# Starting the expert tiles of a graph-attention and mixture-of-experts layer from a first table, before the last batch of rows is dispatched

**Profiler page.** One profiled execution on the slowest core, in us unless ns is written; L12 is line 12 of the kernel. 1 busy time (PEld: TensorE's weight loads), 2 busy tenths in 40 slices (PEclk: granted clock), 3 DMA queues, 4 the chain that ended last, 5 costly groups with the idle time before them and its releaser, 6 DMA issues.

```text
span 435.6 us, 9341 instructions
## 1 busy us (share of the span) xinstructions
PE 329.6 (76%) x2213; PEld 291.0 (67%) x2213; DVE 288.7 (66%) x1218; ACT 273.4 (63%) x891; POOL 168.9 (39%) x243
## 2 busy tenths in 40 slices
PE   0823999999989989999512301999999999999700
PEld 0722787887868777877412201999999999999700
DVE  0698935668597879695777683356666666667345
ACT  1361834779898787876853010688878788888600
POOL 4000000000000626363777662266667676666700
PEclk9975999999999998999755555799999999999955
DMA  3999979999999999958211122122222222222179
GB/s 93 395 420 421 397 278 423 424 420 421 422 420 421 420 418 415 417 198 353 92 49 44 47 71 63 44 75 68 69 73 73 70 63 73 73 62 73 42 265 319
DMA packets 34497, 97.82 MB, mean 225 GB/s; under 512 B 5922, under 2 KB 20512, under 8 KB 26016
## 3 DMA queue, kind: packets, MB, share of 16 engines
q1 hardware_dynamic: 29968, 87.94, 52.2%
q0 software_dynamic: 4496, 9.52, 6.2%
HBM read 85.29 MB, written 12.14 MB: 224 GB/s over the span
## 4 chain that ended last, share of the span: by engine, by line
PE 47%; ACT 19%; DVE 16%; issue 5%; DMA 5%; POOL 4%; SPq 2%; POOLq 0%; DVEq 0%
PE ps L664 15%; PE ps L673 15%; PE ps L558 4%; PE ps L570 3%; POOL disp L485 3%; DVE mask L978 3%; ACT xrow L814 2%; ACT te L803 2%; PE ps L525 2%; ACT L808 2%; ACT L800 2%; ACT sqj L795 2%; ACT vec L806 2%; PE ps L655 2%; DMA vraw<-in_w_gcn 2%
## 5 line engine op out<-in xcount | busy, mean ns | idle before, releaser
L558 PE MATMUL ps<-mask,g 128*128 128x512 f32 x448 | 108.0, 398 | 5.4 <-ACT mask L841 5.4
L470 POOL TENSOR_TENSOR still<-nhalf 128x1 f32<-128x1 f32 x80 | 17.8, 222 | 212.9 <-DVE slot L1312 166.4
L558 PEld LDWEIGHTS ps<-mask,g 128*128 128x128 f32 x448 | 84.0, 190 | 24.1 <-ACT mask L841 6.7
L900 ACT ACTIVATE hT<-ps,b1c 128x128 f32<-128x128 f32 x288 | 81.8, 374 | 2.9 <-PE ps L664 2.6
L664 PE MATMUL ps<-xsT,w1c 128*128 128x128 f32 x576 | 78.8, 281 | 0.0
L493 POOL DMA_INDIRECT planes<-ys,yid x72 | 73.9, 1026 | 12.1 <-issue 11.7
L485 POOL DMA_INDIRECT disp<-xrow,slot x64 | 70.8, 1107 | 18.3 <-issue 18.3
L673 PE MATMUL ps<-w2c,hT 128*128 128x128 f32 x576 | 75.8, 275 | 0.0
L978 DVE TENSOR_SCALAR mask<-raw 128x2048 fp32r<-128x2048 int32 x57 | 69.2, 1223 | 6.0 <-PE ps L558 2.7
L664 PEld LDWEIGHTS ps<-xsT,w1c 128*128 128x128 f32 x576 | 72.4, 197 | 0.2
L673 PEld LDWEIGHTS ps<-w2c,hT 128*128 128x128 f32 x576 | 69.9, 192 | 0.0
(11 more groups left out here) (223 smaller groups left out, 518.5 us busy)
## 6 DMA issues: line engine op xcount, KB each, us to landing
raw<-in_adjT SPq DMA_DIRECT2D x64, 1024.0 KB, 9.9
xs<-disp SPq DMA_DIRECT2D x72, 65.0 KB
w<-in_w SPq DMA_DIRECT2D x2, 2048.0 KB, 10.0
yplane<-planes SPq DMA_DIRECT2D x16, 256.0 KB, 5.3
x<-in_x_rows SPq DMA_DIRECT2D x4, 512.0 KB, 9.0
xT<-in_xT SPq DMA_DIRECT2D x4, 512.0 KB, 9.3
out<-x SPq DMA_DIRECT2D x8, 256.0 KB, 6.0
planes<-ys,yid POOLq DMA_INDIRECT x72
```

Of the source, the lines that this page charges most:

```text
L558: m = mmul(ps[par][:], g[:, k, HALF * h + a, :], edges[:, a], start=(h == 0 and a == 0 and k == 0), stop=(h == 1 and a == HALF - 1 and k = ...
L900: m = act.activation(hT[:, j % 4, k * P:(k + 1) * P], ps[j % 4][:, k * P:(k + 1) * P], ACT.Gelu, bias=b1c[:, j % 4, k:k + 1])
```

**Timings so far.**

| | us |
|---|---|
| median of 3 runs | 441.22 |
| lowest, highest | 438.62, 442.89 |
| the profiled execution: time | 437.33 |
| the profiled execution: span | 435.6 |
| busy in the span: PE, DVE, ACT, POOL | 329.6, 288.7, 273.4, 168.9 |

**Reference program.**

```python
def _L0_ffn_ref(x, Wg, bg, W1, b1, W2, b2):
    xf = x.reshape(-1, D)
    gate_logits = xf @ Wg + bg
    top_w, top_i = jax.lax.top_k(gate_logits, TOP_K)          # TOP_K = 2
    top_w = jax.nn.softmax(top_w, axis=-1)
    w_dense = jnp.sum(jax.nn.one_hot(top_i, E, dtype=xf.dtype) * top_w[..., None], axis=1)
    out = jnp.zeros_like(xf)
    for e in range(E):                                         # E = 8, H = 512, D = 128
        h = jax.nn.gelu(xf @ W1[e] + b1[e], approximate=False)
        out = out + w_dense[:, e:e + 1] * (h @ W2[e] + b2[e])
    return out.reshape(B, L, D)

# x: 4096 x 128 float32, adj: 4096 x 4096 int32
x = x + _L0_gnn_ref(_layernorm(x, axis=-1), adj, 1, L0_gnn_W_gcn, L0_gnn_W_att, L0_gnn_a_att)
x = x + _L0_ffn_ref(_layernorm(x, axis=-1)[None], L0_ffn_Wg, L0_ffn_bg, L0_ffn_W1, L0_ffn_b1, L0_ffn_W2, L0_ffn_b2)[0]
```

**Modification.** The first five batches are counted while the later ones are in work, and a first table gives 24 slots of tiles that these five fill wholly. These slots are loaded, and their first tiles turned, behind ACT's work on the last batch; the Gelu table is loaded after ACT's last root of the last batch, and the gate weights of that batch come from a tanh instead of an exponential and a reciprocal. The last batch's turn, gate and places are interleaved with the first slots on every engine, its dispatch stands behind four result writes on GpSimd, and the second table (47 slots) is made in pieces between slots 6 and 11. There are 71 slots instead of 72. Layer 2 reads its weights directly, by a register that TensorE loads for each slot, so DVE no longer copies them; the layer-1 bias lies beside the layer-1 weights and is copied with them. Layer 1 uses two PSUM banks instead of four, and there are eight result buffers instead of four.

```diff
 HK = H // P
+HB = H + HK
 TOP = 2
 REGION = N + P
-SLOTS = 72
+SLOTS = 71
+FIRST_SLOTS = 24
+YR = 8
+PX = 64
+COUNTED = 5
+LOOPED = 56
...
-        w1c = at("w1c", [P, 4, H], F32, MASK + 6208)[:]
-        w2c = at("w2c", [P, 4, H], F32, MASK + 14400)[:]
+        w1c = at("w1c", [P, 4, HB], F32, MASK + 6208)[:]
...
-        b1c = at("b1c", [P, 4, HK], F32, MASK + 34880)[:]
         ya = at("ya", [P, 2, D], F32, MASK + 34944)[:]
...
-            sp.wait_ge(s_padz, 1)
-            sp.wait_ge(s_pad, 1)
-            for e in range(E):
-                last = sp.value_load(padrow[0:1, e:e + 1], min_val=0, max_val=E * REGION - P)
-                sp.dma_start(disp[bass.ds(last, P), :], pad[:, e, :]).then_inc(s_pd, 16)
+            def load(s, j):
+                rb = sp.value_load(tabi[0:1, 0, bass.ds(s, 1)], min_val=0, max_val=E * REGION + (SPARE - 1) * P)
+                sp.dma_start(xs[:, j, :], disp[bass.ds(rb, P), :]).then_inc(s_xsw[j], 16)
...
+            for b in range(COUNTED):
+                sp.wait_ge(s_sc[b % XR], 16 * TOP * GB * (b // XR + 1))
             sp.wait_ge(s_spare, 16)
             sp.wait_ge(s_tab, 1)
+            sp.wait_ge(s_at, 2 * NB)
+            for s in range(FIRST_SLOTS):
+                if s >= 8:
+                    row_buffer_free(s)
+                load(s, s % 8)
+                if s == FIRST_SLOTS - E - 1:
+                    sp.wait_ge(s_padz, 1)
+                    sp.wait_ge(s_pad, 1)
+                if s >= FIRST_SLOTS - E:
+                    e = s - (FIRST_SLOTS - E)
+                    last = sp.value_load(padrow[0:1, e:e + 1], min_val=0, max_val=E * REGION - P)
+                    sp.dma_start(disp[bass.ds(last, P), :], pad[:, e, :]).then_inc(s_pd, 16)
+            sp.wait_ge(s_tab, 2)
             for i in range(XR):
                 sp.wait_ge(s_sc[i], 16 * TOP * GB * len(range(i, NB, XR)))
             sp.wait_ge(s_pd, 16 * E)
...
-            for b in range(NB):
-                if b == NB - 3:
-                    padding_rows()
+            def dispatch(b):
                 pool.wait_ge(s_sl, b + 1)
-                pass_wait(4 + b % XR, s_sp)
+                if b == NB - 1:
+                    pool.wait_ge(s_gwh, 2)
+                pass_wait(YR + b % XR, s_sp)
                 for c in range(TOP):
                     for k in range(GB):
                         i = c * GB + k
                         pool.indirect_dma_start(disp, bass.IndirectOffsetOnAxis(slot[:, b % XR, i:i + 1], axis=0),
                                                 xrow[:, b % XR, k, c, :], None).then_inc(s_sc[b % XR], 16)
...
+            def results_out(s, j):
+                pool.wait_ge(s_ys, s + 1)
+                pool.wait_ge(s_yi, s + 1)
+                pass_wait(j, s_yp)
+                pool.indirect_dma_start(planes, bass.IndirectOffsetOnAxis(yid[:, j:j + 1], axis=0),
+                                        ys[:, j, :], None).then_inc(s_yo[j], 16)
+            for b in range(COUNTED):
+                dispatch(b)
+            padding_rows()
+            for b in range(COUNTED, NB - 1):
+                dispatch(b)
+            for s in range(4):
+                results_out(s, s)
+            dispatch(NB - 1)
+            for s in range(4, FIRST_SLOTS):
+                results_out(s, s % YR)
+            with pool.Fori(FIRST_SLOTS // YR, SLOTS // YR) as o:
+                for j in range(YR):
+                    results_out(YR * o + j, j)
...
-            gate(NB - 4)
-            rows_of_sums(NB - 1, 1)
-            places(NB - 4)
-            for b in range(NB - 3, NB):
-                turn(b)
-                gate(b)
-                places(b)
...
             def layer1(s, j):
                 pe.wait_ge(s_Tc, s + 1)
                 pe.wait_ge(s_tw, s + 1)
-                if not (isinstance(s, int) and s < 4):
-                    pe.wait_ge(s_ge, s - 3)
+                if isinstance(s, int) and s < 2:
+                    pe.wait_ge(s_ev, NB)
+                else:
+                    pe.wait_ge(s_ge, s - 1)
                 for k in range(HK):
-                    m = mmul(ps[j % 4][:, k * P:(k + 1) * P], w1c[:, j % 4, k * P:(k + 1) * P], xsT[:, j % 4, :],
+                    m = mmul(ps[j % 2][:, k * P:(k + 1) * P], w1c[:, j % 4, k * P:(k + 1) * P], xsT[:, j % 4, :],
                              start=True, stop=True)
                 m.then_inc(s_L1, 1)
             def layer2(s, j):
+                e = pe.value_load(tabi[0:1, 1, bass.ds(s, 1)], min_val=0, max_val=E - 1)
                 pe.wait_ge(s_ge, s + 1)
                 if not (isinstance(s, int) and s < 2):
                     pe.wait_ge(s_ya, s - 1)
                 for k in range(HK):
-                    m = mmul(ps[5 + j % 2][:, 0:D], hT[:, j % 4, k * P:(k + 1) * P],
-                             w2c[:, j % 4, k * P:(k + 1) * P], start=(k == 0), stop=(k == HK - 1))
+                    m = mmul(result_bank(j), hT[:, j % 4, k * P:(k + 1) * P],
+                             w2[:, bass.ds(e * H + k * P, P)], start=(k == 0), stop=(k == HK - 1))
                 m.then_inc(s_L2, 1)
-            pe.wait_ge(s_w, 64)
+            l, m, n, o = NB - 1, NB - 2, NB - 3, NB - 4
+            gate(o)
+            rows_of_sums(l, 1)
+            places(o)
+            for b in (n, m):
+                turn(b)
+                gate(b)
+                places(b)
+            pe.wait_ge(s_w, 48)
             pe.wait_ge(s_tab, 1)
-            turn_rows(0, 0)
-            turn_rows(1, 1)
+            for s in range(4):
+                turn_rows(s, s)
             layer1(0, 0)
-            turn_rows(2, 2)
+            turn(l)
             layer1(1, 1)
-            turn_rows(3, 3)
+            gate(l)
+            layer1(2, 2)
+            layer2(0, 0)
+            turn_rows(4, 4)
+            layer1(3, 3)
+            places(l)
+            layer2(1, 1)
+            turn_rows(5, 5)
...
+            def gate_tanh(b):
+                act.wait_ge(s_dl, b + 1)
+                act.activation(bv[:, 24, :], bv[:, 23, :], ACT.Tanh, scale=0.5).then_inc(s_de, 1)
...
+            def weigh(s, j):
+                act.wait_ge(s_ya, s + 1)
+                if not (isinstance(s, int) and s < YR):
+                    act.wait_ge(s_yp, s - 7)
+                    act.wait_ge(s_yo[j], 2 * (s - j))
+                act.activation(ys[:, j, :], ya[:, j % 2, :], ACT.Copy, scale=xs[:, j, D:D + 1]).then_inc(s_ys, 1)
...
             gate_exp(m)
-            deviation(l)
-            gate_exp(l)
...
             copy_rows(0, 0)
             copy_rows(1, 1)
+            deviation(l)
+            act.preload_act_table(ACT.Gelu)
             gelu(0, 0)
             copy_rows(2, 2)
+            copy_rows(3, 3)
             gelu(1, 1)
-            copy_rows(3, 3)
+            gelu(2, 2)
+            copy_rows(4, 4)
+            gate_tanh(l)
+            weigh(0, 0)
...
+            def gate_halves(b):
+                st, par = Steps(v, s_gwh), b % XR
+                v.wait_ge(s_de, b + 1)
+                st.did(TS(xrow[:, par, :, 0, D], bv[:, 24, :], -0.5, 0.5, ALU.mult, ALU.add))
+                st.did(TS(xrow[:, par, :, 1, D], bv[:, 24, :], 0.5, 0.5, ALU.mult, ALU.add))
...
+            def bias_beside_weights():
+                v.wait_ge(s_gw, 48)
+                v.wait_ge(s_at, 2 * NB)
+                st.did(v.tensor_copy(w1b[:, :, H:HB], b1t[:].rearrange("p (e k) -> p e k", e=E)))
+            def tiles_of(rounding):
+                st.step(TT(cnt[:, 0, :], run[:], region0[:], ALU.subtract))
+                if rounding:
+                    st.step(TS(cnt[:, 0, :], cnt[:, 0, :], float(rounding), None, ALU.add))
+                st.step(v.tensor_copy(cnti[:, 0, :], cnt[:, 0, :]))
+                st.step(TS(cnti[:, 1, :], cnti[:, 0, :], 7, None, ALU.arith_shift_right))
+                st.step(v.tensor_copy(cnt[:, 1, :], cnti[:, 1, :]))
+            def running_tiles():
+                st.step(v.tensor_copy(cnt[:, 2, :], cnt[:, 1, :]))
+                for sh in (1, 2, 4):
+                    a, z = (2, 3) if sh != 2 else (3, 2)
+                    st.did(v.tensor_copy(cnt[:, z, 0:sh], cnt[:, a, 0:sh]))
+                    st.step(TT(cnt[:, z, sh:E], cnt[:, a, sh:E], cnt[:, a, 0:E - sh], ALU.add))
+            def experts(s0, n):
+                slots = slotno[:, 0:n].unsqueeze(2).to_broadcast([P, n, E])
+                st.step(TT(cmpb[:, 0:n, :], cnt[:, 3, :].unsqueeze(1).to_broadcast([P, n, E]), slots, ALU.is_le))
+                st.step(v.reduce_sum(tabs[:, 0, s0:s0 + n], cmpb[:, 0:n, :], AX_X))
+            def tile_rows(s0, n):
+                st.step(TT(cmpb[:, 0:n, :], cmpb[:, 0:n, :], weight[:].unsqueeze(1).to_broadcast([P, n, E]), ALU.mult))
+                st.step(v.reduce_sum(tabs[:, 1, s0:s0 + n], cmpb[:, 0:n, :], AX_X))
+                st.step(TT(tabs[:, 1, s0:s0 + n], slotno[:, 0:n], tabs[:, 1, s0:s0 + n], ALU.add))
+            def table(s0, n, done):
```

(228 more changed lines are left out.)

75 lines of the change are left out of this document (22 added, 53 removed).

**After the run.** Faster: a run takes 4.4% less time than it did.

| | before | changed |
|---|---|---|
| median of 4 runs, us | 440.36 | 420.28 |
| lowest, highest | 438.62, 442.89 | 419.15, 421.74 |
| profiled execution: time, span | 437.33, 435.6 | 420.84, 419.1 |

The ratio is 0.956, 95% interval 0.952 to 0.960: the change saves 20.1 us between the medians, and 16.5 us between the two profiled spans, because the profiled execution of the kernel before (437.33 us) was quicker than its median.

A forecast was written before the change was run, and what follows sets the result against it. Between last batch and expert tiles a serial chain, not an engine, was taken as the bound. Tile 10 ending near 283.5 instead of 298, tile saved and disturbances about cancelling, closing unchanged: 14.5 us off 441.2, 426.5 us, range 418 to 435.

The forecast's parts named there:

- The early start: Between ACT's last root and the tiles: nearly 26 us open, 2.5 us lost to first-table steps, tile 3 ending near 265.5, before 285.
- two tiles: After ACT's last root: two of the early tiles were to run at TensorE's half clock.
- The second table: DVE inside tiles 6 to 10: about 7 us of steps lose some 6 us of lead; tile 10 ends near 283.5, before 298.
- One tile fewer: Expert stage: dropping one tile saves 1.9 us.
- new disturbances: Expert stage: new disturbances of DVE and GpSimd eat about as much as the 1.9 us of the tile saved.
- The last dispatch: GpSimd's eight writes, 1.1 us each, behind tile 3's result: landed by about 281 us, before tile 24 is wanted.
- Strongest way to a loss: TensorE's register load per tile, unhidden: 0.5 us on 71 tiles gives back 35 us, about 461 us; given little chance.
- Sum: Whole kernel: 14.5 us off 441.2, giving 426.5 us; chance of faster by over 1% 0.84.
- The closing 25 us: End of the kernel: the closing 25 us were to stay unchanged.

**Why the prediction was right, and where its terms were off.**

The main cause: 24 tiles that need only the first five batches run while the last batch is gated, dispatched and put into the second table, a time in which TensorE had stood still at half clock (0.00 us busy from 255 to 265 us before, 9.84 after). With the tiles alone held back until the last dispatch, and everything else of the change kept, the kernel took 444.4 us, against 420.3 with the change and 439 to 440 before. So the early start is worth 24.2 us, and the rest of the change by itself costs 4 to 6.

- *The early start: ACT's last root 2.5 us later than before by the first table's steps, tile 3 ending near 265.5 us, a lead of about 19.5 us.* The sum is right, but two errors met in it, and that is luck. Taken as the prediction takes it, where GpSimd picks the result up, tile 3 ends at 264.4 us, before at 285.0, a lead of 20.6 us. But the root itself comes 5.0 us later (248.84 us, before 243.79), and from the root to tile 3 it takes 15.6 us, not the 19.2 that the prediction leaves. Of the 5.0 us, 3.7 are a later end of the graph layer, which the prediction didn't have (see below); from that end to the root it takes 37.4 us instead of 36.1, and in four other profiles 37.0 with the first table's steps and 36.0 to 36.2 without, so these steps cost about 1 us and not 2.5. The way from the root is shorter, at least in part because the half clock ends sooner than for "two tiles": TensorE's granted clock is 0.50 from 250 to 253 us, 0.88 from 253 to 256 and 1.00 from 255 to 265, so after the root only layer 1 of the first tile runs wholly at the lower clock, and full speed is there before the first result is out. How much of the 3.6 us that is, no run shows.
- *The second table costs some 6 us of the lead in tiles 6 to 10 (5 by the prediction's own tile times).* The mechanism was right, the size too large. VectorE's steps for it are 6.6 us, near the 7 of the prediction, and at tile 11 the lead is down by 4.9 us. But result 12 follows result 11 by only 0.85 us: TensorE had run ahead of VectorE, and only what exceeded that was lost, 3.3 us from tile 5 to tile 12 (17.3 us, before 14.0). The prediction counted VectorE's queue alone. With the table's pieces spread over twelve tiles the kernel took 416.15 us instead of 418.80, both with the paddings earlier, so 2.6 of the 3.3 us come back.
- *One tile fewer saves 1.9 us, but new disturbances eat as much.* This was the weakest step. The tiles keep their pace, 9.0 matmuls a us before and after, so the 1.9 us are kept. The disturbance that did come was not one of those named: SyncE writes eight paddings between the loads of tiles 16 to 23, each load or write holds its queue for 1.1 us or more, so the last padding lands at 298.0 us, tile 24 is turned late, and from one result to the next (tile 20 to 21) it takes 3.6 us instead of 1.9. With the paddings three tiles earlier this gap is gone and the kernel took 418.8 us.
- *The last dispatch lands by 281 us, before tile 24 is wanted.* Right as far as the profile shows: its eighth write starts on GpSimd at 275.4 us, the page of the profile gives 2.9 us from issue to landing for such a write, so it lands near 278.3 (an estimate), and SyncE's wait ahead of tile 24 ends with a padding. The prediction followed the dispatch and forgot the paddings, the other thing that tile 24 waits for.
- *Strongest way to a loss: TensorE's register load, 0.5 us a tile, 461 us.* It didn't come. With this part alone in the kernel before the ratio is 1.001 (0.997 to 1.004), and TensorE shows 0.0 us of idle time before 576 layer-2 matmuls. On VectorE the prediction read 33.6 us of idle time over 72 tiles before the change as the same kind of load. The Trainium skill, "TensorE: Matmul & The Clock Gate", section "Architectural detail: the array is 16× 32×32, not 1× 128×128", gives TensorE a queue of 64 instructions and VectorE one of 8. The profiles show the difference between the engines, but not that the queues make it; their depths no run here shows.
- *Sum: 14.5 us off.* Measured 20.1 between the medians, 16.5 between the two profiled executions. (441.2 less 14.5 is 426.7, not the 426.5 of the prediction.) The terms as the profiles correct them: 14.5, plus 1.1 for a larger lead at tile 3, plus 1.7 for the second table (3.3 instead of 5), plus 1.9 for the tile saved, less 1.7 for the paddings, is 17.5; the last result is 16.8 us earlier, and 0.7 us is spread thin. The closing 25 us stay, as forecast (25.1, before 24.8). The rest up to 20.1 is the distance of the profiled executions from the medians, 437.33 us from 440.36 before and 420.84 from 420.28 after.

The later end of the graph layer is a term that the prediction had no reason for. The changed kernel's last eviction of that layer (ACT's copy of a batch's sums out of PSUM) starts at 211.4 us and not at 207.7, in profiles in which TensorE spends more stretches at half clock there: the granted clock from 140 to 200 us is 0.89 and was 0.97. TensorE's 448 large matmuls of the layer take 8.2 us more, and 4.9 us of waits for the masks vanish in exchange. This takes 3.7 us from the lead at the first tile, which would be 24.6 otherwise. Three variants of the changed kernel show it too (209.9, 210.5 and 212.5 us), and the kernel before with direct layer-2 weights doesn't (208.4). The kernel before with gate and places in one PSUM bank, the part of the change that TensorE executes there, shows a third of it: 208.8 us, a clock of 0.94 and a ratio of 1.003 (0.999 to 1.007). Since executions of the kernel before spread over 4 to 7 us, those above 440 us with a mean granted clock of 0.854 to 0.862 and the profiled one with 0.876, it may be partly chance. It is open.

**What to carry to other kernels.**

Where a pipeline waits for a global count before it may start, look for items that are certain before the count is final: here the whole tiles of the first batches filled the wait, and that was all of the gain. What is woven into such a stretch cost here only what exceeded the lead of the engine that sets the pace (3.3 us for 6.6 us of steps), and 2.6 us of it came back when it was put in in small pieces, spread over the items. Before the hand-over to the second part, list everything that the first item of that part waits for, and each queue that carries it, not only the longest transfer.

**What the runs showed of the hardware that was not expected.**

The granted clock halves in the middle of a stream of matmuls in which the records show TensorE busy all the time. Stretches of the changed kernel in the graph layer:

```profile
core 0: us, PE busy (x) PEld busy (x) DVE busy (x) ACT busy (x) POOL busy (x), PEclk, DMA share, GB/s
159.00:165.00 6.00, 6.00 (x40) 4.85 (x39) 5.08 (x18) 4.96 (x8) 0.00 (x0) 1.00 1.02 422
165.00:171.00 6.00, 6.00 (x32) 4.66 (x30) 5.62 (x26) 3.84 (x8) 3.05 (x4) 1.00 1.01 389
171.00:174.00 3.00, 3.00 (x14) 2.63 (x13) 2.50 (x6) 2.95 (x13) 2.69 (x2) 0.63 0.97 372
174.00:177.00 3.00, 3.00 (x8) 2.31 (x7) 2.69 (x20) 2.92 (x7) 2.39 (x3) 0.50 1.04 433
177.00:180.00 3.00, 3.00 (x11) 2.41 (x10) 1.38 (x7) 2.62 (x14) 2.39 (x3) 0.73 0.99 408
```

From 174 to 177 us the clock is at its lower level, 1.2 GHz, and 8 matmuls start instead of some 15, after twelve microseconds of full busy time at the upper one. From 99 us on such stretches come in the changed kernel near 108, 131, 153, 174 and 197 us, about once a batch, and in the kernel before once, near 172 us. The Trainium skill, "TensorE: Matmul & The Clock Gate", section "HAM oscillation — how this bites in real kernels", ties such a fall to idle gaps of TensorE. The records here show none ahead of it, but ends of matmuls are modelled in them, so short gaps would not be seen. Gaps that the records do show don't sort the stretches either: in the kernel before TensorE waits 1.6 us for a mask before 121.67 us and the clock stays at 1.00 up to 168 us, and it waits 2.1 us before 164.34 us and the clock falls near 171 us. What makes it fall is open.
